# Attention values as the stationary side in column tiles, and a pipeline of three stages

**Profiler page.** The page is one execution under the profiler, slowest core; times in us unless marked ns, Lnnn a source line. Parts: engine busy times, 40 slices in busy tenths (PEclk is TensorE's granted clock), DMA queues, the critical chain, the costliest instruction groups (busy, mean ns, idle before and its releaser), DMA issues.

```text
span 393.1 us, 8198 instructions
## 1 busy us (share of the span) xinstructions
PE 359.3 (91%) x2862; PEld 343.5 (87%) x2862; DVE 264.2 (67%) x620; ACT 193.2 (49%) x411; POOL 163.5 (42%) x166
## 2 busy tenths in 40 slices
PE   2877899989999999999999999999999999978782
PEld 2767899879999999999999999999999999977681
DVE  3894545874688568885689568856888476913575
ACT  2472464438264836375554926483636544461240
POOL 3541760076202960179005930296017900492051
PEclk9995799999999999999999999999999999998898
DMA  7933040114103050202312140305020110010001
GB/s 246 392 145 60 14 125 26 20 41 127 37 3 62 24 160 3 37 22 73 115 14 44 37 151 0 59 17 169 2 35 23 45 36 2 2 37 8 0 2 53
DMA packets 24644, 24.27 MB, mean 62 GB/s; under 512 B 15888, under 2 KB 17456, under 8 KB 24240
## 3 DMA queue, kind: packets, MB, share of 16 engines
q1 hardware_dynamic: 24336, 23.42, 20.8%
q10 hardware_dynamic: 288, 0.59, 0.4%
HBM read 18.43 MB, written 2.10 MB: 52 GB/s over the span
## 4 chain that ended last, share of the span: by engine, by line
issue 39%; PE 24%; POOL 24%; DVE 7%; ACT 2%; POOLq 1%; DMA 1%; DVEq 0%; SPq 0%
PE ring L377 9%; POOL h_s L1210 7%; POOL x_res L1222 4%; PE p_v L433 4%; POOL rstd L1216 2%; POOL x_res L1224 2%; POOL o_n L1222 2%; PE p_s L377 2%; PE p_t L420 2%; POOL x_n L1250 2%; POOL ctx_s L1262 2%; POOL v_bd L1204 2%; DVE xhat L862 1%; PE p_s L402 1%; PE p_v L436 1%
## 5 line engine op out<-in xcount | busy, mean ns | idle before, releaser
L813 DVE TENSOR_REDUCE neg_max<-p_s 128x4 f32<-128x308 f32 x128 | 58.4, 476 | 43.3 <-PE p_s L406 39.3
L1214 POOL TENSOR_TENSOR var_eps<-mean_var,eps 128x2 f32<-128x2 f32 x23 | 4.5, 197 | 190.9 <-DVE mean_var L847 149.0
L1040 ACT ACTIVATE prob_t<-p_t 128x640 f32<-128x640 f32 x64 | 45.4, 710 | 71.1 <-PE p_t L421 70.7
L433 PE MATMUL p_v<-v_bd,prob_t 128*128 128x34 f32 x512 | 64.1, 270 | 1.8 <-ACT prob_t L1040 1.8
L433 PEld LDWEIGHTS p_v<-v_bd,prob_t 128*128 128x128 f32 x512 | 62.5, 191 | 3.3 <-ACT prob_t L1040 2.6
L1030 ACT ACTIVATE prob<-diff 128x512 f32<-128x512 f32 x64 | 41.0, 640 | 32.4 <-DVE diff L820 32.0
L377 PE MATMUL ring<-w_s,h_s 128*128 128x256 f32 x384 | 51.7, 290 | 3.9 <-POOL h_s L1210 3.2
L820 DVE TENSOR_TENSOR diff<-p_s,neg_max 128x308 f32<-128x308 f32 x128 | 54.7, 469 | 0.1
L377 PEld LDWEIGHTS ring<-w_s,h_s 128*128 128x128 f32 x384 | 47.7, 194 | 6.4 <-POOL h_s L1210 6.4
L377 PE MATMUL ring<-xn_s,w_s 128*128 128x256 f32 x384 | 49.2, 284 | 0.0
L377 PEld LDWEIGHTS ring<-xn_s,w_s 128*128 128x128 f32 x384 | 46.5, 190 | 0.1
(11 more groups left out here) (103 smaller groups left out, 630.4 us busy)
## 6 DMA issues: line engine op xcount, KB each, us to landing
ctx_t<-in_ctx_t SPq DMA_DIRECT2D x16, 256.0 KB, 3.8
x_t<-in_x_t SPq DMA_DIRECT2D x7, 512.0 KB, 3.5
k_bd<-k_s SPq DMA_DIRECT2D x56, 38.5 KB, 2.2
ctx_ab<-in_ctx_ab SPq DMA_DIRECT2D x8, 256.0 KB, 4.0
w<-in_w SPq DMA_DIRECT2D x2, 1024.0 KB, 9.6
x_n<-in_x_n SPq DMA_DIRECT2D x8, 256.0 KB, 2.9
out<-o_n SPq DMA_DIRECT2D x7, 256.0 KB, 2.0
k_bd<-k_s SPq DMA_DIRECT2D x64, 19.2 KB, 1.9
```

The source lines that it names most:

```text
L433: pe.matmul(pv_all[:, half * PAIRS + j, :], prob_t[:, j * P:(j + 1) * P], v_bd[layer][:, 0, half * PAIRS + j, :], start=(half == 0 and j = ...
L813: dve.tensor_reduce(neg_max[:, n * BH:(n + 1) * BH], four[:, n], AX_X, ALU.max, negate=True)\
L1040: act.activation(prob_t[:], pt_flat, ACT.Copy).then_inc(prob_t_ready[layer], 1)
```

**Old kernel.**

| what | value |
|---|---|
| median time | 395.75 us |
| the profiled execution: its time, its span | 395.17 us, 393.1 us |
| TensorE matmul busy | 359.3 us, 91% |
| TensorE weight load busy | 343.5 us, 87% |
| VectorE, ScalarE, GpSimd busy | 264.2, 193.2, 163.5 us |
| mean granted clock of TensorE | 0.965 |

**Computes.**

```python
# layer 0: query = x, key = value = ctx
v = value.reshape(B, -1, HEADS, HEAD_DIM) @ wv      # k and q likewise
scores = jnp.einsum('bqhd,bkhd->bhqk', q, k)
attn = jax.nn.softmax(where(mask == 0, -1e20, scores) / sqrt(EMBED), axis=-1)
out = jnp.einsum('bhqk,bkhd->bqhd', attn, v).reshape(B, S, E)
x = layernorm(out @ w_out + b_out + query, g1, beta1)
ff = jax.nn.relu(x @ w_ff1 + b_ff1) @ w_ff2 + b_ff2
x = layernorm(ff + x, g2, beta2)
# layer 1: query = that x, key = value = ctx
q, k, v = split_heads(x @ W_Q.T), split_heads(ctx @ W_K.T), split_heads(ctx @ W_V.T)
p = jax.nn.softmax(where(mask == 1, -1e9, q @ k.T / sqrt(D_K)), axis=-1)
out = layernorm(concat(p @ v) @ W_O.T + x, gamma, beta)
```

**Modification.** The turned probabilities become the moving side: two query tiles together, 256 columns. The stationary side is a block of 128 keys (of the 616 head-and-key rows laid end to end in five blocks) by 32 columns, a pair of heads. Each of the four pairs has its own 32 columns of the array (`tile_position`) and its own 32 output partitions, in two rounds. The output comes out with channels on partitions, so the attention is no longer turned. Row sums come from a reduction on VectorE; their inverses are widened to 16 columns a head, turned on TensorE and multiplied on GpSimd. Layer-1 values are computed once for 77 keys and placed into their blocks by 12 DMAs a batch; those of layer 0 are loaded in place. An iteration holds layer 0 of batch b, the feed-forward part of f = b − 1, layer 1 of l = b − 2 and the output projection of t = b − 3, and all iterations are written out. The low parts of x and of the attention move to GpSimd, the normalising to ScalarE. The iteration of TensorE is shown without what it does for the first batch alone.

```diff
+def value_pieces():
+    for h in range(HH):
+        at = h * KEYS
+        while at < (h + 1) * KEYS:
+            n = min((h + 1) * KEYS, (at // P + 1) * P) - at
+            yield h, at // P, at % P, at - h * KEYS, n
+            at += n
+PIECES = len(list(value_pieces()))
...
+        order = [unit for i in range(B + 2)
+                 for unit in [(0, i, u) for u in range(UNITS) if i < B] + [(1, i - 2, u) for u in range(UNITS) if 0 <= i - 2]]
+        def before(unit, n=1):
+            at = order.index(unit) - n
+            return order[at] if at >= 0 else None
+        def pair_before(layer, b, half, n=1):
+            unit = before((layer, b, half * QT), n * QT)
+            return unit and (unit[0], unit[1], unit[2] // QT)
...
+            def values_to_blocks(b):
+                sp.wait_ge(v1_ready, nth(b, 1))
+                for h, j, row, key, n in value_pieces():
+                    c = (h % 2) * HD
+                    dst = v_bd[1][row:row + n, :, j - h // 2, h // 2, c:c + HD]
+                    src = v1_n[key:key + n].rearrange("p (g e) -> p g e", g=EC)[:, :, h * HD:(h + 1) * HD]
+                    sp.dma_start(dst, src).then_inc(v1_moved, 16)
...
-            def values(layer, b, u, before):
-                half = u % EC
-                pe.wait_ge(prob_t_ready[layer], nth(b, UNITS, u))
-                if u == 0:
-                    pe.wait_ge(v_bd_ready[layer], nth(b, 1))
-                if half == 0 and before is not None:
-                    pe.wait_ge(att_ready[before[0]], nth(before[1], QT, before[2] // EC))
-                for j in range(PAIRS):
-                    pe.matmul(pv_all[:, half * PAIRS + j, :], prob_t[:, j * P:(j + 1) * P],
-                              v_bd[layer][:, 0, half * PAIRS + j, :], start=(half == 0 and j == 0), stop=False,
-                              skip_group_check=True)
-                pe.matmul(pv_all[:, half * PAIRS:(half + 1) * PAIRS, :], prob_t[:, PAIRS * P:],
-                          v_bd[layer][:, 1, half * PAIRS:(half + 1) * PAIRS, :], start=False, stop=True,
-                          skip_group_check=True).then_inc(pv_mm[layer], 1)
+            def values(layer, b, half):
+                past = pair_before(layer, b, half)
+                if past is not None:
+                    pe.wait_ge(pv_ready[past[0]], nth(past[1], EC, past[2]))
+                pe.wait_ge(rden_b_ready[layer], nth(b, UNITS, half * QT + QT - 1))
+                for qt in range(QT):
+                    pe.transpose(p_v[:, S + qt * P:S + (qt + 1) * P], rden_b[half][:, qt, :], ident[:])
+                pe.wait_ge(prob_t_ready[layer], nth(b, UNITS, half * QT + QT - 1))
+                if half == 0:
+                    if layer == 0:
+                        pe.wait_ge(ld_v0, 16 * b + 16)
+                    else:
+                        pe.wait_ge(v1_moved, 16 * PIECES * (b + 1))
+                for r in range(ROUNDS):
+                    for j in range(PAIRS):
+                        own = slice(j * 2 * HD, (j + 1) * 2 * HD)
+                        last = pe.matmul(p_v[own, 0:S], v_bd[layer][:, half, r, j, :], prob_t[half][:, j + r, :],
+                                         start=(r == 0), stop=(r == ROUNDS - 1), tile_position=(0, j * 2 * HD),
+                                         skip_group_check=True)
+                last.then_inc(pv_mm[layer], 1)
...
-            def values_1(b, part, bank):
...
+            def keys_and_values_1(b, o):
+                if b == 0:
+                    pe.wait_ge(wv1_b_ready, 1)
+                pe.wait_ge(ctx_b_ready, nth(b, 1))
                 for c in range(EC):
-                    last = products(bank[:, part * E:(part + 1) * E], lambda l: ctx_s[:, l, c, part * P:(part + 1) * P],
-                                    lambda r: wv1_s[:, r, c, :], c == 0, c == EC - 1)
-                last.then_inc(v1_mm, 1)
...
@@ tensor engine, one iteration (new) @@
+            def body(i, b, f, l, t):
+                if b is not None:
+                    scores(0, b, 0)
+                if t is not None:
+                    turn(1, t, 3)
+                if f is not None:
+                    turn_rows(0, f, bank(i, XT0))
+                if l is not None:
+                    keys_and_values_1(l, bank(i, KV1))
+                if t is not None:
+                    values(1, t, 1)
+                if b is not None:
+                    scores(0, b, 1)
+                    turn(0, b, 0)
+                if f is not None:
+                    pe.wait_ge(xn_b_ready[0], nth(f, 1))
+                    if l is not None:
+                        pe.wait_ge(q_b_ready, nth(l, EC, EC - 1))
+                    ff1(f, 0, bank(i, G0))
+                    ff1(f, 1, bank(i, G1))
+                if b is not None:
+                    scores(0, b, 2)
+                    turn(0, b, 1)
+                if f is not None:
+                    if l is not None:
+                        pe.wait_ge(k_b_ready[1], nth(l, 1))
+                    ff1(f, 2, bank(i, G2))
+                    pe.wait_ge(h_ready, nth(f, FC, 1))
+                    ff1(f, 3, bank(i, G3))
+                if b is not None:
+                    values(0, b, 0)
+                if b is not None:
+                    scores(0, b, 3)
+                    turn(0, b, 2)
+                if f is not None:
+                    ff2_rows(f, bank(i, R0), 0)
+                if l is not None:
+                    scores(1, l, 0)
+                if b is not None:
+                    turn(0, b, 3)
+                if b is not None and b + 1 < B:
+                    keys_0(b + 1, bank(i, K0))
+                if f is not None:
+                    ff2_rows(f, bank(i, R1), 1)
+                if b is not None:
+                    values(0, b, 1)
+                if l is not None:
+                    scores(1, l, 1)
+                    turn(1, l, 0)
+                if t is not None:
+                    if f is not None:
+                        pe.wait_ge(y_ready[1], nth(f, QT, 0))
+                    project(1, t, bank(i, PROJ1))
+                if l is not None:
+                    scores(1, l, 2)
+                    turn(1, l, 1)
+                if b is not None:
+                    if b + 1 < B:
+                        pe.wait_ge(k_b_ready[0], nth(b + 1, 1))
+                    elif f is not None:
+                        pe.wait_ge(h_ready, nth(f, FC, 5))
+                    project(0, b, bank(i, PROJ0))
+                if f is not None:
+                    turn_rows(1, f, bank(i, XT1))
+                if l is not None:
+                    values(1, l, 0)
+                if l is not None:
+                    scores(1, l, 3)
+                    turn(1, l, 2)
+                if f is not None:
+                    pe.wait_ge(xn_b_ready[1], nth(f, 1))
                     if t is not None:
+                        pe.wait_ge(y_ready[2], nth(t, 1))
+                    query_1(f, bank(i, Q))
...
+            def inverse_sums(layer, b, u):
+                half, qt = u // QT, u % QT
+                dve.wait_ge(prob_ready[layer], nth(b, UNITS, u))
+                dve.tensor_reduce(den[:], prob[qt][:, 0:FLAT].rearrange("p (h k) -> p h k", h=HH), AX_X, ALU.add)\
+                   .then_inc(den_ready[layer], 1)
+                dve.wait_ge(den_ready[layer], nth(b, UNITS, u))
+                dve.reciprocal(rden[:], den[:]).then_inc(rden_ready[layer], 1)
+                dve.wait_ge(rden_ready[layer], nth(b, UNITS, u))
+                past = pair_before(layer, b, half, 2)
+                if past is not None:
+                    dve.wait_ge(pv_mm[past[0]], nth(past[1], EC, past[2]))
+                dve.tensor_copy(rden_b[half][:, qt, :].rearrange("p (h c) -> p h c", h=HH),
+                                rden[:].unsqueeze(2).to_broadcast((P, HH, HD))).then_inc(rden_b_ready[layer], 1)
...
+            def exponential(layer, b, u):
                 act.wait_ge(diff_ready[layer], nth(b, UNITS * BANKS, u * BANKS + 1))
+                past = before((layer, b, u), 2)
+                if past is not None:
+                    act.wait_ge(turned_mm[past[0]], nth(past[1], UNITS, past[2]))
+                    act.wait_ge(den_ready[past[0]], nth(past[1], UNITS, past[2]))
+                act.activation(prob[u % QT][:, 0:FLAT], diff[:].rearrange("p h k -> p (h k)"), ACT.Exp,
+                               scale=SCALE[layer]).then_inc(prob_ready[layer], 1)
+            def copy_turned(layer, b, u):
+                half, qt = u // QT, u % QT
                 act.wait_ge(turned_mm[layer], nth(b, UNITS, u))
+                past = pair_before(layer, b, half, 2)
+                if past is not None:
+                    act.wait_ge(pv_mm[past[0]], nth(past[1], EC, past[2]))
+                act.activation(prob_t[half][:, :, qt * P:(qt + 1) * P], pt_blocks, ACT.Copy).then_inc(prob_t_ready[layer], 1)
+            def copy_values(layer, b, half):
```

(204 more changed lines are left out.)

840 lines of the change are left out of this document (288 added, 552 removed).

**Effect.** Run time went up by 9.3%.

The kernel after takes 432.09 us (median of four runs, 430.73 to 433.57) beside 395.35 us for the kernel before: a ratio of 1.093, 95% interval 1.0878 to 1.0983. It is 36.7 us slower, against a forecast of 36 us faster.

The account below looks back on a forecast made before the run. TensorE's work was taken to set the 43 us period, falling to 37 to 38 with mutual waits. Six full iterations save 5.5 us each: 395.75 − 33 − 3 = 360 us, between 343 and 390.

Parts of the forecast that it names:

- Four column tiles side by side: TensorE's new values: a pair takes about 1 us, 4 us a batch with four pairs, saving 7.8.
- The way to the other side that the prediction named: Column tiles run one after the other: 15.4 us a batch against 11.8, period 45.6, kernel 412 us; slower given 0.15.
- What the old values cost: TensorE's values before the change: 64.1 + 30.6 us over eight batches, 11.8 us a batch.
- The turning of the inverse sums: On TensorE it replaces the turning of the attention; claimed even, no change in time.
- A period of 37 to 38 us: Middle of the run: TensorE has about 34 us a batch, four close engines wait on each other, so 37 to 38.
- VectorE's added sums: Eight sums over 616 elements, 0.8 us each; with reciprocal and widening 1.2 us a unit, 9.6 a batch.
- Both shorter iterations together cost about what one full one did: First full iteration's layer-1 half moves to an additional one at the already thin end; 3 us taken off the total.
- The start of the launch: Stages before the first batch's feed-forward: the prediction has no term for a loss there.

**Why the prediction was wrong.**

The kernel was forecast at 360 us, between 343 and 390, faster with a chance of 0.82; it took 432.09. The main cause of the loss is a cost at the two ends of the launch, paid once whatever the number of batches. With four batches in place of eight the kernel after is still 32.2 us slower than the kernel before (256.99 against 224.75), of 36.7 us with eight. The work saved on TensorE, 42.4 − 37.5 = 4.9 us a batch or 39 us over eight, could barely have paid for this, and it turned into waits. Where the two ends lie is seen from the first feed-forward products of the first and of the last batch, in the kernel before and in the kernel after:

```profile
43.58 3.75 PE L377 MATMUL ring<-xn_s,w_s 128*128 128x256 f32 x24
341.66 2.98 PE L377 MATMUL ring<-xn_s,w_s 128*128 128x256 f32 x24
```

```profile
56.34 3.31 PE L399 MATMUL ring<-xn_s,w_s 128*128 128x256 f32 x24
357.81 5.92 PE L399 MATMUL ring<-xn_s,w_s 128*128 128x256 f32 x48
```

The first batch gets there 12.8 us later. Between the two the kernel after takes 3.4 us more over seven periods. Behind the second, where the third stage adds its iteration, it needs 428.8 − 357.8 = 71.0 us in place of 51.4, 19.6 us more.

- **Four column tiles side by side: right.** A pair's sixteen instructions take 1.00 us from the first to the next operation's start, as forecast, 4.0 us a batch. The Trainium skill says in "TensorEngine Tiling (Array Packing)", Key Properties, that different tiles can load weights and multiply in parallel; the trace agrees: at a granted clock of 0.50 sixteen such instructions took 1.87 us, 0.12 each, while one of the same 256 columns on the whole array took 0.46 us where the score products ran just as slowly. The way to the other side that the prediction named, column tiles one after the other, did not happen.
- **What the old values cost: mis-sized.** The prediction took 11.8 us a batch from the groups' busy time. Busy time counts the pipelined tail that already overlaps the next operation. From start to start a unit's values took 1.12 us in the kernel before, eight units 9.0:

```profile
221.11 0.97 PE L433 MATMUL p_v<-v_bd,prob_t 128*128 128x34 f32 x8
...
222.23 0.30 PE L402 MATMUL p_s<-m_bias,ident_b 128*128 128x308 bf16 x1
```

 So the values save 5.0 us, not 7.8. The turning of the inverse sums, forecast as even with that of the attention, takes 1.3 us a batch against 0.8, and TensorE's work came to 37.5 us a batch, not 34.
- **A period of 37 to 38 us: wrong, and this is one of the three steps that failed.** The prediction added 3 to 4 us of mutual waiting to 34. The waiting was 5.3 us on top of 37.5 even at the full clock, and with the clock's drops a batch more cost 43.8 us (the kernel with eight batches against that with four). VectorE, ScalarE and GpSimd had 31, 27 and 26.5 us of work in it, as forecast, so no engine filled it; a good part of the waiting came from the order of two lists. TensorE's list reached the turn of layer 0's normed rows 2.7 us before the chain of sum, statistics, deviation and norming was through. ScalarE's norming, waiting in that chain, held the query copy behind it, and VectorE waited 3.35 us for that. With the turn moved two items later alone the kernel took 441.9 us, with the query copy moved ahead alone 428.9, with both 417.8 and a period of 41.25 us. So neither change alone gave back what both did. With both, the stretch between the first feed-forward products of the first and the last batch took 8.5 us less than in the kernel before, so the saving came through in part, and the two ends still cost 28.8 us (10.8 and 18.1).
- **VectorE's added sums: right in size (0.785 us each, forecast 0.8), and not the main cause.** With 8 of 77 keys in each sum, 36.8 us of VectorE's work went and the kernel took 426.9 us, 5.2 less.
- **"Both shorter iterations together cost about what one full one did": wrong, the second step that failed.** Meant are the first iteration with feed-forward but without layer 1, and the additional one at the end. They have half the units each, but not half the length. The first takes 40.6 us (the scores of layer 0 begin at 46.7 and 87.3), the additional one 29.2 (the last turns of the old layer 1 begin at 385.4 and 414.6): 69.8 us together, 27 more than the 42.65 of a full one in the kernel before. The prediction even took 3 us off here, and gave no source for them. A shorter iteration has less work beside it, but the same chain through norming, feed-forward and query, and TensorE waits in it; its granted clock was 0.69 in the stretch from 28 to 72 us, against 0.80 in the stretch of the kernel before that answers to it.
- **The start of the launch: put at nothing, the third step that failed.** Up to the first batch's feed-forward both kernels have the same stages, so the 12.8 us lost there are not the third stage's. The last values of the first batch begin 7.2 us later (33.1 against 25.9), and its projection 10.6 us later (44.0 against 33.4), with 6.30 us of idle time:

```profile
41.86 0.72 POOL L1195 TENSOR_TENSOR att<-pv 128x256 f32<-128x256 f32 x1
...
43.98 2.90 PE L399 MATMUL ring<-w_vout_s,att_s 128*128 128x256 f32 x12 [6.30 <-POOL att_s L1197]
```

 The values lay ready for GpSimd at 35.7 us. Its multiplication began at 41.86, behind the low parts of a weight (36.72 to 39.06) and of the next x (39.19 to 41.79) in GpSimd's list. The work moved to GpSimd fits into its idle time in the middle of the run, but at the start it stands behind the preparation of the weights. VectorE's sums have a part in the start too: with 8 of 77 keys in each sum the projection began 3.5 us earlier, at 40.5.
- **The end in particular.** The query of the last batch is done at 384.9 and its scores begin at 397.9, 13.0 us later; in the kernel before they follow in 1.5. The additional iteration starts with that batch's keys, and these have to be placed by DMA:

```profile
388.65 1.07 PE L463 MATMUL p_v<-prob_t,v_bd 128*32 128x256 f32 x16
397.92 0.41 PE L425 MATMUL p_s<-m_bias,ident_b 128*128 128x308 bf16 x1 [8.19 <-DMA k_bd<-k_s]
```

 These two lines are TensorE's timeline of the kernel after, with 8.19 us of idle time. A part of it is again the order of a list. The low part of the keys is ready at 388.6, but SyncE, which issues the DMAs, first waits for an output tile that GpSimd finishes at 390.7:

```profile
390.72 0.35 SPq L385 DMA_DIRECT2D out<-o_n  x1
391.17 5.16 SPq L322 DMA_DIRECT2D k_bd<-k_s  x8
```

 Of the 28.7 us that the kernel after needs more from the last copy of x on, 9.1 stand before the last batch's feed-forward, 2.2 in it, 11.5 here, and 5.8 in its layer 1, part of which runs at a lower granted clock (0.72 over the last 49 us). In the middle of the run other batches cover the same wait.

What stays open: the four-batch runs show that about 32 us are paid once a launch, and the traces show where. That the 19.6 us at the end are the third stage's, and the 12.8 us at the start those of the moved work and of the lists, is read from the traces and not shown by a run: a kernel with the new values in the old two stages was not tried, nor one with GpSimd's list in another order at the start. An earlier placing of the last keys and the 1.5 us wait for the hidden layer's low part were not tried either.

**What to carry to other kernels.**

Ask of a deeper pipeline what its half-filled iterations cost from the chain that runs through them, not from the work in them: here about 32 us at the two ends of the launch, 19.6 of them behind the last batch's first feed-forward product, stood against 4.9 us of work saved in each of eight batches, even before any of that was lost to waits. When work moves to an engine that idles in the middle of the run, look at what stands ahead of it in that engine's list at the start. Size a saving on a pipelined engine from start to start in the timeline, not from a group's busy time. When the busiest engine sheds work and the period stays, look for the operation that opens a list too early on two engines at once, and move both.

**What the runs showed of the hardware.**

- Behind a stall of 2.7 us TensorE's granted clock fell in some iterations and not in others with the same list: the same eight instructions behind it took 1.83 us at 225.2 (granted clock 0.50) and 1.01 us at 268.0 (1.00). Stretches of one and the same list had 0.92, 0.96 and 1.00 as mean granted clock, and 45.06, 43.33 and 42.80 us. With the query copy and the turn both moved, which filled the stall, three stretches in a row had 1.00 and 41.25 to 41.27 us.
- VectorE's copy of 128x128 float32 within SBUF took 0.23 us by itself and 1.31 us while GpSimd ran an elementwise operation on two weight tiles. The reduction just before it was not slowed:

```profile
28.96 3.32 POOL L1251 TENSOR_TENSOR w_s<-w,w_s 128x1024 fp32r<-128x1024 f32 x1
30.00 0.78 DVE L776 TENSOR_REDUCE den<-prob 128x8 f32<-128x616 f32 x1
30.82 0.20 DVE L779 RECIPROCAL rden<-den 128x8 f32<-128x8 f32 x1
31.05 1.31 DVE L784 COPY rden_b<-rden 128x128 f32<-128x128 f32 x1
```

 This is the kernel after, VectorE and GpSimd. The copy ended at 32.36, just after GpSimd's operation (32.28). The Trainium skill, "GPSIMD Engine Reference", Specifications, lists the SBUF interfaces as shared with VectorE, with contention where a VectorE instruction runs in a mode of two ports or has two SBUF inputs. The copy and the reduction have one SBUF input each, so by that page the copy would have run in such a mode and the reduction not; no run here shows the mode.
- Four column tiles of 32 columns gave close to their full factor. At the full granted clock such an instruction of 256 float32 columns took 0.06 us from start to start, and at a granted clock of 0.50 it took 0.12 us (sixteen in 1.87 us, from 33.09 on). On the whole array four instructions of 256 float32 columns took 1.84 us at the start of the run (from 12.85 on), 0.46 each, 3.9 times as much. The two rates are the same by the score products: two of them took 0.90 us at 10.9 us, the same 0.90 us at 46.8 with a granted clock of 0.50, and 0.55 us later. The record has the granted clock at the start of the run as 1.00 all the same, so there the durations say more than the clock does.
